# Rotary embedding on chunks of first or second halves of the heads, side steps of VectorE and ScalarE one interval later, maxima that alternate between two heads

## The edit

1. In the first attention a chunk now holds the first or the second halves of all heads. The rotated projections (`turn` on TensorE) are gone: from the two chunks of a pair, VectorE makes four products and GpSimd a difference and a sum. The weight is brought into this order by four copies on ScalarE at the start; the two rotated weights and a head mask are no longer loaded. A stack now needs all four chunks of its batch, since each holds parts of all heads. Slots are placed anew.
2. VectorE and ScalarE take the plan with each side step moved behind the next score (`lagged`, LAG = 1); TensorE, GpSimd and the DMA queue keep the plan.
3. The maxima go over two heads by turns, with the parity opposite to that of the score ahead, and each round has an even number of them.

```diff
-            lambda b: ([("shift", b, 1)], [("turn", b + 1, 2)], [("proj", b - 1, 0)]),
...
+            lambda b: ([("out", b - 1, 0)], [("guarded", b + 2, 1), ("stack", b + 1, 1)], [("chunk", b + 2, 0)]),
+            lambda b: ([("shift", b, 1)], [("chunk", b + 2, 1)], [("proj", b - 1, 0)]),
+            lambda b: ([("heads", b, 0)], [("turn", b + 2, 0)], [("mend", b - 1, 0), ("proj", b - 1, 1)]),
+            lambda b: ([("clamp", b + 2, 0)], [("clamp", b + 2, 1)], [("mend", b - 1, 1)]),
...
-            units = maxima(64 * b + lead + 64 * r // rounds, 64 * b + lead + 64 * (r + 1) // rounds)
+            units = maxima(64 * b + lead + 2 * (32 * r // rounds), 64 * b + lead + 2 * (32 * (r + 1) // rounds))
...
+def lagged(plan, n):
+    scores = [i for i, step in enumerate(plan) if step[0] == "score"]
+    out, held = plan[:scores[0]], []
+    for step in plan[scores[0]:]:
+        if step[0] == "score":
+            out += [other for left, other in held if left == 0]
+            held = [(left - 1, other) for left, other in held if left]
+            out.append(step)
+        elif step[0] == "max":
+            out.append(step)
+        else:
+            held.append((n, step))
+    return out + [other for _, other in held]
+
+def max_unit(n):
+    h = 2 * (n // 8) + 1 - n % 2
+    return h, n // 2 % NT
...
# scalar, vector
-                for kind, b, j in L.plan:
+                for kind, b, j in L.late:
...
# scalar, at the start
+            for w in (0, 2):
+                for o in range(2):
+                    last = nc.scalar.activation(w0[:, w + 1, :, o * P:(o + 1) * P].rearrange("p k (h r) -> p k h r", h=H),
+                                                w0[:, w].rearrange("p k (h o r) -> p k o h r", h=H, o=2)[:, :, o], ACT.Copy)
+                last.then_inc(w_turned, 1)
...
# gpsimd
-                        nc.gpsimd.tensor_tensor(rot[:, 0, :], rot[:, 0, :], rot[:, 1, :], ALU.add).then_inc(L.turned, 1)
+                        nc.gpsimd.tensor_tensor(roped[2 * j][:], roped[2 * j][:], rot[:, 1, :], ALU.subtract).then_inc(L.turned, 1)
+                        nc.gpsimd.tensor_tensor(roped[2 * j + 1][:], roped[2 * j + 1][:], rot[:, 0, :], ALU.add) \
+                            .then_inc(L.turned, 1)
...
# vector
-                        V.tensor_tensor(rot[:, i, :], misc_b[u % 2][:], rope[:, i, :], ALU.mult).then_inc(L.misc_read[u % 2], 1)
+                        V.tensor_tensor(roped[j][:], misc_b[u % 2][:], rope[:, 0, :], ALU.mult)
+                        V.tensor_tensor(rot[:, j % 2, :], misc_b[u % 2][:], rope[:, 1, :], ALU.mult) \
+                            .then_inc(L.misc_read[u % 2], 1)
...
# tensor
-                    if kind in ("chunk", "turn"):
+                    if kind == "chunk":
...
-                            w = w0[:, 2 * (j % 2) + (kind == "turn")]
+                            w = w0[:, 2 * (j // 2) + 1, :, (j % 2) * P:(j % 2 + 1) * P]
...
-                        h, qt = j // NT, j % NT
+                        h, qt = max_unit(j)
```

More of the change, by code:

```diff
@@ L48 @@
 CSLOTS = 4
+LAG = 1
 MOE_ORDER = [(0, 0), (0, 1), (0, 2), (1, 0), (0, 3), (1, 1), (1, 2), (1, 3)] + \
@@ L62, in attention_plan @@
     plan = []
-    def chunks(b, *which):
-        parts = ("chunk", "turn", "clamp") if rope else ("chunk",)
-        return [(part, b, i) for i in which for part in parts]
     def maxima(first, end):
@@ L72, in guards, with pair @@
         return [(part, b, i) for i in range(KD) for part in ("guard", "guarded")]
+    def pair(b, w):
+        return [("chunk", b, 2 * w), ("chunk", b, 2 * w + 1), ("turn", b, w), ("clamp", b, 2 * w), ("clamp", b, 2 * w + 1)]
     def gates(b):
@@ L78, in attention_plan @@
     if rope:
-        plan += guards(0) + chunks(0, 0, 1) + [("stack", 0, 0)] + chunks(0, 2, 3) + [("stack", 0, 1)] + gates(0)
+        plan += guards(0) + pair(0, 0) + pair(0, 1) + [("stack", 0, 0), ("stack", 0, 1)] + gates(0)
         plan += [("value", 0, 0), ("value", 0, 1)]
-        plan += maxima(0, 8) + guards(1) + maxima(8, 16) + chunks(1, 0) + maxima(16, 32) + [("shift", 0, 0)] + chunks(1, 1) + [("stack", 1, 0)]
-        plan += maxima(32, lead)
+        plan += maxima(0, 8) + guards(1) + maxima(8, 12) + pair(1, 0) + maxima(12, 24) + pair(1, 1) + maxima(24, 32)
+        plan += [("shift", 0, 0), ("stack", 1, 0)] + maxima(32, 36) + gates(1) + maxima(36, lead)
         slots = [
@@ L85, in attention_plan @@
             lambda b: ([("heads", b - 1, 3)], [("guarded", b + 2, 0)], [("guard", b + 2, 1)]),
-            lambda b: ([("out", b - 1, 0)], [("guarded", b + 2, 1)], [("chunk", b + 1, 2)]),
-            lambda b: ([("shift", b, 1)], [("turn", b + 1, 2)], [("proj", b - 1, 0)]),
[L88 to L95, removed]
+            lambda b: ([("out", b - 1, 0)], [("guarded", b + 2, 1), ("stack", b + 1, 1)], [("chunk", b + 2, 0)]),
+            lambda b: ([("shift", b, 1)], [("chunk", b + 2, 1)], [("proj", b - 1, 0)]),
+            lambda b: ([("heads", b, 0)], [("turn", b + 2, 0)], [("mend", b - 1, 0), ("proj", b - 1, 1)]),
+            lambda b: ([("clamp", b + 2, 0)], [("clamp", b + 2, 1)], [("mend", b - 1, 1)]),
+            lambda b: ([("value", b + 1, 0)], [("norm", b - 1, 0)], [("value", b + 1, 1)]),
+            lambda b: ([("heads", b, 1)], [("norm", b - 1, 1)], [("chunk", b + 2, 2)]),
+            lambda b: ([("chunk", b + 2, 3)], [("turn", b + 2, 1)], [("clamp", b + 2, 2)]),
+            lambda b: ([("clamp", b + 2, 3), ("stack", b + 2, 0)], [("shift", b + 1, 0)], [("pick", b + 2, 0)]),
+            lambda b: ([("heads", b, 2)], [("gate", b + 2, 0)], [("gate_v", b + 2, 0)]),
+            lambda b: ([("gate_p", b + 2, 0)], [("gate_m", b + 2, 0)], []),
         ]
@@ L103, in attention_plan @@
     else:
-        plan += [("xt", 0, 0), ("xt", 0, 1)] + chunks(0, 0, 1) + [("stack", 0, 0)]
-        plan += chunks(0, 2, 3) + [("stack", 0, 1), ("value", 0, 0), ("value", 0, 1), ("xt", 1, 0), ("xt", 1, 1)]
+        plan += [("xt", 0, 0), ("xt", 0, 1), ("chunk", 0, 0), ("chunk", 0, 1), ("stack", 0, 0)]
+        plan += [("chunk", 0, 2), ("chunk", 0, 3), ("stack", 0, 1), ("value", 0, 0), ("value", 0, 1), ("xt", 1, 0), ("xt", 1, 1)]
         plan += maxima(0, 32) + [("shift", 0, 0)] + maxima(32, lead)
@@ L147, in group_end @@
     return G_CH * (max(k for k, (g, _) in enumerate(MOE_ORDER) if g == n) + 1)
+def lagged(plan, n):
[14 more added lines that the diff above has]
+    return h, n // 2 % NT
 def misc_uses(plan):
-    size = {"chunk": 1, "turn": 1, "gate": 1, "gate_v": 1, "value": 1, "shift": 1, "heads": 1, "out": 2, "proj": 1, "xt": 1}
+    size = {"chunk": 1, "gate": 1, "gate_v": 1, "value": 1, "shift": 1, "heads": 1, "out": 2, "proj": 1, "xt": 1}
     first, n = {}, 0
@@ L199, in build @@
         alpha = place("alpha", [P, 1], f32)
-        hmask = place("hmask", [P, KD, H], f32)
+        owner = place("owner", [P, H], f32)
+        turn_sign = place("turn_sign", [P, 1], f32)
         bmask = place("bmask", [H, D], f32)
@@ L314, in build @@
         pool_chain = sem("pool_chain")
+        w_turned = sem("w_turned")
         dve_chain = sem("dve_chain")
@@ L322, in layer @@
             L.plan = attention_plan(per_quad, r)
+            L.late = lagged(L.plan, LAG)
             L.use = misc_uses(L.plan)
@@ L367, in parked @@
         def parked(L, c):
-            return L.parked[c % 2], (64 if L.rope and c % 2 else 32) * (c // 2 + 1)
+            n = c // 2 + 1
+            return L.parked[c % 2], 32 * n + 32 * (n // 2) * L.rope
         moe = Phase()
@@ L429, in _ @@
                 if b == 0:
-                    sp.dma_start(w0[:], w0_d).then_inc(ld_w0, 16)
-                    for dst, src in ((rope, rope_d), (hmask, hmask_d), (bmask, bmask_d), (tailm, tail_d), (bern, bern_d),
-                                     (ident, ident_d)):
+                    for first, end in ((0, 1), (2, 3), (4, 6)):
+                        sp.dma_start(w0[:, first:end], w0_d[:, first:end]).then_inc(ld_w0, 16)
+                    for dst, src in ((rope, rope_d), (ident, ident_d), (bmask, bmask_d), (tailm, tail_d), (bern, bern_d)):
                         sp.dma_start(dst[:], src).then_inc(ld_w0, 16)
@@ L468, in attention @@
                             sp.dma_start(f_raw[:], ffn_d).then_inc(ffn.raw, 16)
-                    if kind == ("clamp" if L.rope else "chunk"):
+                    if kind == "clamp":
+                        c, which, turned = 4 * b + j, j // 2, j % 2
+                        if b >= 2:
+                            for half in range(2):
+                                sp.wait_ge(L.stacked[half], 16 * STACK_N * (b - 1))
+                        sp.wait_ge(L.split_done, c + 1)
+                        cuts = [(L.col_at[0], 0, SB), (EV, EV, RB)] if which else [(0, 0, T)]
+                        for i, part in enumerate((st_hi, st_lo)):
+                            rows = park[b % 2, i, which].rearrange("(p o) t -> o p t", o=2)[turned]
+                            for to, at, n in cuts:
```

(59 more changed lines are left out.)

12 lines of the change are left out of this document (7 added, 5 removed).

## What the kernel has to compute

```python
def _rotate_half(x):
    hd = x.shape[-1]
    x1, x2 = (x[..., :hd // 2], x[..., hd // 2:])
    return jnp.concatenate([-x2, x1], axis=-1)
...
def proj(w):
    return (h @ w.T).reshape(B, T, H, hd).transpose(0, 2, 1, 3)
Q, K, V = (proj(wq), proj(wk), proj(wv))          # H = 16 heads of hd = 16
...
Q = Q * cos + _rotate_half(Q) * sin
K = K * cos + _rotate_half(K) * sin
...
scores = jnp.einsum('bhqd,bhkd->bhqk', Q, K) / np.sqrt(hd).astype(np.float32)
scores = jnp.where(cam[None, None, None, :], scores, neg)   # first attention: 51 first and 256 last keys
probs = jax.nn.softmax(scores, axis=-1)
...
out = jnp.einsum('bhqk,bhkd->bhqd', probs, V)
```

## Where the time went without the edit

| | us |
|---|---|
| time, median of 3 runs | 1351.99 |
| lowest and highest run | 1351.29, 1354.18 |
| profiled execution, its own time | 1362.26 |
| its span in the trace | 1360.5 |
| TensorE matmuls busy | 1201.4 (88%) |
| VectorE busy | 821.2 (60%) |
| ScalarE busy | 480.2 (35%) |
| GpSimd busy | 178.9 (13%) |

### Profiler output for the unedited kernel

One profiled execution on the slowest core, in us unless ns is written; L12 is line 12 of the kernel. 1 busy time (PEld: TensorE's weight loads), 2 busy tenths in 40 slices (PEclk: granted clock), 3 DMA queues, 4 the chain that ended last, 5 costly groups with the idle time before them and its releaser, 6 DMA issues.

```text
span 1360.5 us, 16280 instructions
## 1 busy us (share of the span) xinstructions
PE 1201.4 (88%) x5872; PEld 774.2 (57%) x5872; DVE 821.2 (60%) x1674; ACT 480.2 (35%) x866; POOL 178.9 (13%) x121
## 2 busy tenths in 40 slices
PE   5689899999867899999999998677999999889996
PEld 1243343434436788888888887433444334368885
DVE  3565576663766766665665656465677767644444
ACT  0024444544332322222222222104565646743221
POOL 5421132210113001110110100500000000110000
PEclk9668999976668999999999998758898979999999
DMA  6530323331011232222222211164425144000000
GB/s 220 94 63 29 68 47 63 64 48 36 1 39 57 79 118 91 95 63 97 91 62 96 62 63 31 40 116 92 64 63 94 51 82 121 2 0 17 1 16 31
DMA packets 51600, 87.35 MB, mean 64 GB/s; under 512 B 11168, under 2 KB 20928, under 8 KB 50112
## 3 DMA queue, kind: packets, MB, share of 16 engines
q1 hardware_dynamic: 51520, 86.32, 25.9%
HBM read 68.57 MB, written 17.72 MB: 63 GB/s over the span
## 4 chain that ended last, share of the span: by engine, by line
PE 70%; DVE 13%; DMA 5%; issue 3%; SPq 3%; POOL 3%; ACT 2%; DVEq 0%; POOLq 0%; ACTq 0%
PE bank L1271 22%; PE bank L1280 13%; PE bank L1218 8%; PE bank L1233 8%; PE bank L1158 6%; PE bank L1199 4%; DMA ks<-park 4%; DVE mx L960 3%; SPq L492 2%; PE bank L1183 2%; PE bank L1262 2%; PE bank L1243 1%; DMA park<-st_lo 1%; DVE stats L760 1%; PE bank L1105 1%
## 5 line engine op out<-in xcount | busy, mean ns | idle before, releaser
L960 DVE TENSOR_REDUCE mx<-bank 128x1 f32<-128x307 f32 (+1 forms) x512 | 271.8, 576 | 110.1 <-PE bank L1199 108.7
L669 ACT ACTIVATE probs<-bank 128x512 f32<-128x512 f32 (+1 forms) x448 | 248.2, 593 | 198.1 <-PE bank L1218 195.1
L1199 PE MATMUL bank<-ks,qs 48*128 48x308 f32 (+1 forms) x512 | 195.2, 463 | 38.1 <-DMA ks<-park 21.4
L1218 PE MATMUL bank<-qs,ks 64*128 64x512 f32 (+1 forms) x448 | 184.6, 522 | 17.6 <-ACT probs L669 17.6
L1218 PEld LDWEIGHTS bank<-qs,ks 64*128 64x128 f32 (+1 forms) x448 | 70.4, 191 | 189.5 <-ACT probs L669 117.9
L1271 PE MATMUL bank<-x_th,m_hi 128*128 128x512 f32 x384 | 153.0, 398 | 6.7 <-DVE prod L1025 6.7
L710 ACT ACTIVATE silu<-bank 128x512 f32<-128x512 f32 x96 | 57.4, 598 | 282.7 <-PE bank L1271 282.7
L1271 PE MATMUL bank<-x_th,m_lo 128*128 128x512 f32 x384 | 152.1, 396 | 0.0
L1271 PE MATMUL bank<-x_tl,m_hi 128*128 128x512 f32 x384 | 150.7, 392 | 0.0
L1199 PEld LDWEIGHTS bank<-ks,qs 48*128 48x128 f32 x512 | 101.1, 219 | 83.0 <-DVE mx L960 44.0
L1025 DVE TENSOR_TENSOR prod<-bank,silu 128x512 f32<-128x512 f32 x96 | 66.2, 690 | 123.1 <-PE bank L1271 123.1
(11 more groups left out here) (166 smaller groups left out, 1676.4 us busy)
## 6 DMA issues: line engine op xcount, KB each, us to landing
qs<-park SPq DMA_DIRECT2D x96, 128.0 KB, 4.3
c_wide<-park_c SPq DMA_DIRECT2D x64, 192.0 KB, 2.8
m_raw<-in_moe SPq DMA_DIRECT2D x8, 1152.0 KB, 6.7
c_wide<-park_c SPq DMA_DIRECT2D x64, 128.0 KB, 2.9
park<-st_hi SPq DMA_DIRECT2D x24, 256.0 KB, 2.0
park<-st_lo SPq DMA_DIRECT2D x24, 256.0 KB, 2.3
ks<-park SPq DMA_DIRECT2D x48, 128.0 KB, 7.5
c_wide<-park_c SPq DMA_DIRECT2D x64, 64.0 KB, 2.7
```

The source lines that it names most:

```text
L669: nc.scalar.activation(probs[0:n, s % P_RING, :], score_b[s % SCORE_N][0:n, :], ACT.Exp, scale=HD ** -0.5).then_inc(L.exp_done, 1)
L960: V.reduce_max(mx[:, par, qt, h:h + 1], max_b[n % MAX_N][:, first:], AX).then_inc(L.max_done, 1)
L1199: mm(max_b[n % MAX_N][:, first:], qs[b % 2][rows, h // 2, qt * P:(qt + 1) * P], ks[b % 2][rows, h // 2, first:], start=True, stop=True).th ...
L1218: mm(score_b[s % SCORE_N][0:n, :], ks[b % 2][rows, h // 2, at:at + n], qs[b % 2][rows, h // 2, :], start=True, stop=True).then_inc(L.score ...
```

## Expected

The prediction took TensorE to set the pace where the change acts. Of 68 us gross gain about half, 34 us, would arrive, less 5 us at the start and some rounding: 1352 - 31 = 1321 us, range 1290 to 1345 us.

## On the chip

Slower: a run takes 1.2% more time than it did.

The changed kernel takes 1371.06 us (median of 4 runs, 1366.59 to 1378.18) against 1351.94 us: a ratio of 1.0124, with a 95% interval of 1.0085 to 1.0162. The medians differ by 19 us; the ratio stands for 17 us. The profiled execution took 1375.47 us, its span is 1373.7 us.

The account below looks back on a forecast made before the run.

Parts of the forecast that it names:

- What leaves TensorE should mostly leave the time: In both attentions TensorE sets the pace, busy 38.85 of 40 us and 221.16 of 240 us in two stretches.
- such waits and a lower clock: Longer waits for VectorE's maxima and stack reloads, and lower clock in more stretches: about half of 68 us gain arrives.
- The removed projections: First attention: 16 rotated projections of 1.98 us go; four stand in the opening, the other twelve give about 24 us.
- The alternating maxima: Opposite parity lets score and maximum start together: 128 pairs per attention gain, 18 us in the first, 26 in the second.
- the prediction's own prices: Gain per equal-parity pair made opposite: 0.14 us in the first attention (0.57 against 0.43 us), an estimated 0.2 in the second.
- The lag: Should remove some short waits of the exponentials and may make TensorE wait for a side bank; counted as nothing.
- The opening: At the start, weight copies and sign steps add about 2 us, a first stack awaiting four chunks about 3 us more.
- The sum: Whole kernel: 34 us of gain, less 5 us at the start, less some rounding: 1352 - 31 = 1321 us.
- The strongest way to a slower kernel: First attention's near-full clock falls to about 0.62, 100 us become 160, ending near 1380 us; slower by over 0.2%: chance 0.09.

Follow-up runs that it names:

- the rotary part alone: The changed kernel without the lag and without the alternating maxima, which go head by head as before: 1372.49 us, ratio 1.0136 to the kernel before.

## Looking back

### Why the prediction was wrong

The prediction said 1321 us, with a range of 1290 to 1345 us; the kernel took 1371 us. The main cause of its being slower than before is a wait that the new list of steps makes. In the list that the DMA queue follows, the reload of a stack of heads that is first read some rounds into the next batch's scores stands ahead of the negated maxima that the next batch's first score needs. In the trace those maxima were ready at 160.2 us and left at 172.2 us; TensorE waited 5.4 us for them, and 5.1 us at the next batch. With that one reload moved behind the maxima the kernel took 1351.1 us instead of 1371.1 us, and its ratio to the kernel before fell from 1.0124 to 1.0023, which is 14 us. The two waits are 10.5 us of this. The rest is not pinned down: the time at half clock falls from 328 to 293 us, which stands for 17 us and overlaps with the waits, but in the profiled executions 4.6 us of the difference lie ahead of the moved step, where both kernels do the same at different clocks.

That the kernel did not become faster has a second cause. With the rotary part alone and the reload moved, without the lag and without the alternation, span times clock fell by 30 us against the kernel before, as the removed projections would have it, and the time at half clock rose by 71 us, 36 us of time: a ratio of 1.0042.

Point by point:

- "What leaves TensorE should mostly leave the time": this is the step that failed. TensorE's busy time fell by 34 us, but waits took its place (the scores of batches 0 to 2 hold 17 us more time without a matmul, the opening 15 us more), and the mean granted clock fell from 0.910 to 0.880, which is 85 us more at half clock, or 42 us (38 us against the 0.907 of the kernel before on another chip). Span times clock fell by 20 us; the clock took about twice that. The prediction did expect such waits and a lower clock, but let them take only half of the gain.
- The removed projections, about 24 us for the twelve outside the opening: rightly sized as TensorE work. With each remaining projection of the first attention computed twice, 16 more, the kernel without the queue's wait took 24 us (by the ratios) to 30 us (by the medians) more, against 16 times 1.98, 31.7 us. But a plan had to be made for them, and the rotary part alone is slower: 1372.5 us, or 1359.7 us with the reload moved.
- The alternating maxima, 44 us gross: mis-sized. Alone in the kernel before they gave 12 us. The count was too high: in the lists 65 maxima of the first attention and 106 of the second stand right behind a score of their own parity, not 128 in each, so that the prediction's own prices give 30 us. And the price of one pair does not hold for all: before, two pairs of equal parity in a row end 0.74 us after their start, as two of opposite parity do, while a single pair of equal parity ahead of other work takes 0.66 us against 0.33 us.
- The lag, "nothing": wrong. It makes TensorE wait for the copy of the heads, 7.9 against 1.8 us in the first attention and 11.6 against 2.4 us in the second, and leaving it out took the kernel with the reload moved from 1351.1 to 1344.6 us (ratios to before of 1.0023 and 0.9929). In the second attention, which the rotary part does not touch, it cost all that the alternation gave: 275 us before, 261 us with the alternation alone, 276 us with both (273 us with the reload moved), in one profiled execution each.
- The opening, 5 us more: it was 13.4 us more (first score at 104.8 instead of 91.4 us). The prediction missed that five gate steps of batch 1 had been moved into it. Moving them back gave 8 us there and cost 8 us in the scores of batch 0, so 5 to 6 us is what the opening really lost. The size came out right by luck: the two reasons given, weight copies ahead of the first projection and a first stack that waits for four chunks, would both delay the first maximum, and it came at 48.6 instead of 50.3 us, with the first projection at 14.5 us as before. The loss arises behind it, among the steps of batch 1.
- The sum: 34 us of gain less 5 us is 29 us, not the 31 us that the prediction subtracts. The range hides this.
- The strongest way to a slower kernel named the clock, and the clock did fall, but neither as far nor for that reason. In the scores it was 0.80, 0.81 and 0.77 where it had been 0.84, 0.98 and 0.80, not 0.62; and with the dense projections back it was 0.891 and 0.892, still under 0.907.

The granted clock around the first wait, in the changed kernel and then with the reload moved:

```profile
170.00:175.00 5.00, 2.41 (x14) 0.77 (x14) 4.69 (x19) 1.58 (x3) 0.00 (x0) 1.00 1.10 159
180.00:195.00 15.00, 14.05 (x58) 5.78 (x58) 8.71 (x22) 6.81 (x13) 2.54 (x2) 0.50 0.42 57
```

```profile
165.00:170.00 5.00, 3.25 (x17) 1.22 (x18) 4.69 (x19) 2.59 (x5) 0.00 (x0) 1.00 1.08 170
175.00:185.00 10.00, 9.92 (x42) 4.29 (x40) 6.26 (x15) 4.33 (x8) 1.27 (x1) 0.50 0.27 47
```

It was full before the wait, and not at half, as had been supposed before the reload was moved, and half from the wait on; a score takes 0.67 us there and 0.43 us some 20 us later. The Trainium skill, in "TensorE: Matmul & The Clock Gate", under "HAM oscillation — how this bites in real kernels", tells of a kernel whose clock drops to half with each wait for a DMA. At this wait the trace agrees. But with the reload moved the clock fell to half at the same place without a wait for a DMA, behind idle gaps of 1.05 us and less, so removing the wait did not keep it up there: batch 1's clock was 0.82 after 0.81.

That the write of the maxima took 4.1 us behind twelve stack transfers and 1.6 us without them fits what the Trainium skill says in "DMA: Bandwidth & Descriptors", under "Queues, rings and completion order": descriptors are consumed in ring order on each DMA engine.

What stays open: with the waits gone and the projections doubled, the kernel does about the matmul work of before (span times clock of 1230 against 1225 us) and still takes 1381 us against 1354 us. 5 us of this are the product, which holds the lag's waits, the opening and the alternation's gain together; 24 us are a clock of 0.892 instead of 0.907, and no run isolates which of the new placements lowers it.

### What to carry to other kernels

A list of steps that several engines follow in order is also the order of the DMA queue: when a step moves, look for what now stands behind it there, above all a small transfer that the next stage waits for, and put transfers that aren't needed soon behind it. Price an overlap from whole rounds, not from one pair, and count the pairs in the list: a matmul that doesn't overlap with its forerunner may already overlap with its follower. Freed matmul time can come back as time at half clock, as 36 us against 30 us here; compare span times clock and time at half clock separately, each with the kernel before in the same session.

### What the runs showed of the hardware

- In two kernels that do the same up to 155 us, the mean granted clock between 115 and 140 us was 0.74 in one execution and 0.96 in the other, and the same step was reached 4.6 us apart. One execution's clock in a stretch of 25 us does not tell what a change did.
- With 16 more projections in the first attention the mean granted clock stayed at 0.892 in the kernel with the reload moved.
- Scores on rows 0 to 63 and maxima on rows 64 to 111, or the other way round, start in the same 10 ns and take 0.5 us together at full clock. The Trainium skill, in "TensorEngine Tiling (Array Packing)", under "Key Properties", says that different tiles of the array can load weights and multiply in parallel; the trace agrees.
- Where two pairs of equal parity follow one another, the second score starts with the first, 0.33 us ahead of the maximum that the list puts between them (1059.06 and 1059.39 us in the kernel before).
- A 16 KB write to DRAM (8 x 512 values of 4 bytes) could be read back 1.6 us after its issue behind four parking writes, and 4.1 us behind twelve stack transfers.
